# Routed experts: 39 tiles in a ring of three buffers, rounds written out

**Trace summary.** The page is one execution under the profiler, slowest core; times in us unless marked ns, Lnnn a source line. Parts: engine busy times, 40 slices in busy tenths (PEclk is TensorE's granted clock), DMA queues, the critical chain, the costliest instruction groups (busy, mean ns, idle before and its releaser), DMA issues. The chain is left out here.

```text
span 1280.4 us, 18754 instructions
## 1 busy us (share of the span) xinstructions
PE 858.2 (67%) x5850; PEld 470.4 (37%) x5851; DVE 828.7 (65%) x1770; ACT 564.1 (44%) x1077; POOL 308.9 (24%) x417
## 2 busy tenths in 40 slices
PE   4038966979998989983341079904568888733795
PEld 2002312323332322220341079902327565532684
DVE  5078755768877888831874034438449999979346
ACT  2003654567666777783110035502335555521454
POOL 1201633452454222230333700063000000012101
PEclk9556987998998999997665589956778999976897
DMA  3840171073017200003603112120040000000002
GB/s 107 133 65 1 50 123 37 18 142 59 26 35 143 45 27 19 19 26 97 214 1 94 51 46 59 55 56 25 0 156 12 11 12 12 2 3 0 1 2 66
DMA packets 49831, 65.73 MB, mean 51 GB/s; under 512 B 9344, under 2 KB 37632, under 8 KB 48224
## 3 DMA queue, kind: packets, MB, share of 16 engines
q1 hardware_dynamic: 47712, 60.63, 20.2%
q0 software_dynamic: 2048, 4.20, 1.1%
HBM read 36.88 MB, written 24.38 MB: 48 GB/s over the span
## 5 line engine op out<-in xcount | busy, mean ns | idle before, releaser
L545 DVE TENSOR_REDUCE p_max_slots<-p_sq 128x2 f32<-128x1024 f32 (+2 forms) x288 | 341.3, 1221 | 96.6 <-PE p_sq L419 61.5
L609 ACT ACTIVATE p_probs<-p_st 128x512 f32<-128x512 f32 x576 | 301.0, 605 | 187.6 <-PE p_st L451 187.5
L451 PE MATMUL p_st<-p_q_operands,p_k_operands 64*128 64x512 bf16 (+3 forms) x768 | 191.6, 344 | 46.3 <-issue 16.2
L405 PE MATMUL p_sq<-p_k_operands,p_q_operands 56*128 56x512 bf16 (+3 forms) x768 | 180.9, 359 | 60.7 <-DVE p_max_slots L545 42.3
L459 PE MATMUL p_o_ps<-p_probs,p_v_with_ones 128*32 128x512 f32 (+3 forms) x1536 | 164.4, 526 | 0.5 <-POOL p_probs L730 0.5
L730 POOL TENSOR_SCALAR_AFFINE_SELECT p_probs<-p_probs 128x512 f32<-128x512 f32 x128 | 78.9, 635 | 223.3 <-ACT p_probs L609 223.2
L451 PEld LDWEIGHTS p_st<-p_q_operands,p_k_operands 64*128 64x128 bf16 x768 | 51.5, 96 | 193.3 <-DVE p_max_slots L545 75.5
L1544 DVE TENSOR_SCALAR p_band_terms<-p_x 128x1024 bf16<-128x1024 f32 x128 | 79.8, 689 | 30.9 <-ACT p_x L1502 30.9
L1195 ACT ACTIVATE p_hT<-p_h_ps,ln_b 128x128 f32<-128x128 f32 x160 | 45.6, 368 | 109.8 <-PE p_h_ps L1155 109.8
L1475 PE MATMUL p_y_ps<-VP,p_pT 128*128 (+1 forms) x512 | 67.8, 288 | 30.3 <-DVE Y L1579 27.0
L1475 PEld LDWEIGHTS p_y_ps<-VP,p_pT 128*128 128x128 f32 x512 | 63.0, 200 | 52.0 <-issue 45.5
(11 more groups left out here) (211 smaller groups left out, 1389.6 us busy)
## 6 DMA issues: line engine op xcount, KB each, us to landing
heads_out<-p_o_sb SPq DMA_DIRECT2D x32, 256.0 KB, 2.0
qk_parts<-p_split SPq DMA_DIRECT2D x48, 128.0 KB, 2.4
w_all<-in_w SPq DMA_DIRECT2D x2, 2048.0 KB, 15.8
f_w<-in_f_w SPq DMA_DIRECT2D x2, 2048.0 KB, 9.8
sorted_in<-p_zeros SPq DMA_DIRECT2D x1, 2560.0 KB, 10.5
p_xs<-sorted_in SPq DMA_DIRECT2D x40, 64.0 KB, 1.8
sorted_out<-p_y SPq DMA_DIRECT2D x40, 64.0 KB, 1.6
p_q_operands<-qk_parts SPq DMA_DIRECT2D x6, 384.0 KB
```

Source lines behind the costliest of these rows:

```text
L405: mm = pe.matmul(bank[:, m2, at:at + w], Q2[rows, buf, pair, qb * P:(qb + 1) * P], K2[rows, buf, pair, k0:k0 + w], start=(at == 0), stop=n ...
L451: mm = pe.matmul(bank[:, off:off + w], K2[rows, buf, pair, kb * P:(kb + 1) * P], Q2[rows, buf, pair, q0:q0 + w], start=True, stop=True)
L545: dve.tensor_reduce(slots[:, gg % 2, pp:GH:2, at:at + (count - 1) * step + 1:step], sq[item % 2][:, :, :].rearrange("p m (a k) -> p m a k" ...
L609: act.activation(PT[:, n % TILES, 2 * pp + m2, :], st[item % 3][:, :], ACT.Exp, scale=SCALE).then_inc(s_exp, 1)
```

**Old kernel.**

- median of three runs: 1283.45 us
- profiled execution, its own time: 1282.13 us
- its span in the trace: 1280.4 us
- TensorE matmul busy over the span: 858.2 us (67%)
- VectorE busy: 828.7 us (65%)
- ScalarE busy: 564.1 us (44%)
- GpSimd busy: 308.9 us (24%)
- first load of rows in `experts`: 740.7 us from the start
- last addition in `experts`: 834.9 us from the start

**Computes.**

```python
assign = jnp.argmax(x @ centroids.T, axis=1)
order = jnp.argsort(assign)
xs, es = x[order], assign[order]
for e in range(8):
    h = _layernorm(xs, ln_g[e], ln_b[e])
    h = jax.nn.relu(h @ w1[e].T + b1[e])       # 128 -> 512
    ye = xs + h @ w2[e].T + b2[e]              # 512 -> 128
    y = y + jnp.where((es == e)[:, None], ye, 0.0)
out_sorted = alpha * y + (1.0 - alpha) * xs
```

**Change tried.** The ring has three buffers, so `MAXTILES` is 39 and there are 13 rounds of three. The rounds are unrolled in Python instead of looped on the engines. The PSUM banks, two of each kind, now go by the tile's number, since three is odd. Load `i + RING` is still issued after transpose `i` and after store `i - 1`.

```diff
-RING = 4
+RING = 3
 
 MAXTILES = -(-(T + E0 - 1) // RING) * RING
...
         def rounds(eng, body):
-            with eng.Fori(0, ROUNDS - 1) as k:
-                body(k, False)
-            body(ROUNDS - 1, True)
+            for k in range(ROUNDS):
+                body(k, k == ROUNDS - 1)
...
-                pe.transpose(x_ps[r % 2][:, :], xs[:, r % RING, :], ident[:, :]).then_inc(s_tr, 1)
+                pe.transpose(x_ps[i % 2][:, :], xs[:, r % RING, :], ident[:, :]).then_inc(s_tr, 1)
...
-                    mm = pe.matmul(h_ps[r % 2][:, c, :], w1[:, r % RING, c * P:(c + 1) * P], xin[:, r % RING, :],
+                    mm = pe.matmul(h_ps[i % 2][:, c, :], w1[:, r % RING, c * P:(c + 1) * P], xin[:, r % RING, :],
                                    start=True, stop=True)
...
-                    act.wait_ge(s_h, i + 5)
+                    act.wait_ge(s_h, i + 1 + RING)
```

More of the change, by code:

```diff
@@ L1164, in output @@
                 for c in range(FC):
-                    mm = pe.matmul(y_ps[r % 2][:, :], hT[:, r, c, :], W2[:, bass.ds(e, 1), c, :].rearrange("p a d -> p (a d)"),
+                    mm = pe.matmul(y_ps[i % 2][:, :], hT[:, r, c, :], W2[:, bass.ds(e, 1), c, :].rearrange("p a d -> p (a d)"),
                                    start=(c == 0), stop=(c == FC - 1))
@@ L1191, in body @@
                     act.wait_ge(s_y, i + 1)
-                    act.wait_ge(s_h, i + 5)
+                    act.wait_ge(s_h, i + 1 + RING)
                     act.sem_inc(apart["act"], 1)
                     for c in range(FC):
-                        act.activation(hT[:, r, c, :], h_ps[r % 2][:, c, :], ACT.Relu,
+                        act.activation(hT[:, r, c, :], h_ps[i % 2][:, c, :], ACT.Relu,
                                        bias=small[:, bass.ds(e, 1), 2 + c]).then_inc(s_r, 1)
@@ L1207, in scale @@
                 dve.wait_ge(s_tr, i + 1)
-                dve.tensor_scalar(xin[:, r % RING, :], x_ps[r % 2][:, :], small[:, bass.ds(e, 1), 0],
+                dve.tensor_scalar(xin[:, r % RING, :], x_ps[i % 2][:, :], small[:, bass.ds(e, 1), 0],
                                   small[:, bass.ds(e, 1), 1], ALU.mult, ALU.add).then_inc(s_in, 1)
@@ L1225, in body @@
                     dve.wait_ge(s_out[r], 16 * k + 16)
-                    dve.tensor_tensor(y[:, r, :], y_ps[r % 2][:, :], b2[:, bass.ds(e, 1), :].rearrange("p a d -> p (a d)"),
+                    dve.tensor_tensor(y[:, r, :], y_ps[i % 2][:, :], b2[:, bass.ds(e, 1), :].rearrange("p a d -> p (a d)"),
                                       ALU.add).then_inc(s_yo, 1)
```

**After the run.** The edit cost 1.2% of the run time.

| | before | after |
|---|---|---|
| median | 1282.73 us (4 runs, 1281.36 to 1284.49) | 1297.41 us (4 runs, 1293.78 to 1305.27) |
| ratio | | 1.0122, 95% interval 1.0073 to 1.0171 |
| profiled execution | 1282.13 us, span 1280.4 us | 1293.78 us, span 1292.0 us |
| first to last transpose in `experts` | 86.3 us, 40 tiles | 98.6 us, 39 tiles |

The change made the kernel slower by 1.2%. The profiled execution after is the fastest of its four. Its own excess of 11.6 us lies in the routed experts: the first transpose comes 0.8 us earlier (741.7 for 742.5), the last 11.4 us later (840.26 for 828.82), and the gather of the next stage begins 11.0 us later (849.24 for 838.25). The rest of the program adds 0.6 us.

The account below looks back on a forecast made before the run. TensorE was taken to set the pace before, the load chain after: 9.6 us plus 17 turns of 5.15 us reach 97.2 us against 86.3, 10.9 us more. Forecast 1294 us, range 1286 to 1302.

Parts of the forecast that it names:

- The wait on the loads: Routed experts, ring of three: a load behind a store lands 1.2 us after its tile's transpose was due.
- The length of a turn: Routed experts, transpose through addition, store and next load to landing: 5.37 us, less 0.2, taken as 5.15 us per two tiles.
- What writing out is worth: Unrolled rounds: 0.2 us less address work on SyncE and VectorE per two tiles, and no hardware loop turns.
- The rival: Landings and issues on SyncE shorten until TensorE stays full: 80 us to last transpose, kernel near 1277 us; faster chance 0.09.
- Start and end: Routed experts: tile 4 transposed about 9.6 us after tile 0, last tile 97.2 us after it, what follows unchanged.
- The clock: TensorE, waiting a fifth of its time, could leave full speed; no separate size, partly held in the range's upper end.

**Why the prediction was right, and where its terms were off.**

The main cause of the measured outcome: with three buffers for the loaded rows, and each load issued by SyncE behind the store of an earlier tile, load, transpose, products, addition, store and next load form a closed chain of 5.19 us per two tiles (98.6 us over the 38 steps from the first to the last transpose, twice 2.59 us). TensorE alone needs 1.90 us a tile. Giving the loaded rows a fourth buffer, with everything else as after the change, took that stretch from 98.6 to 76.4 us and the kernel to 1269.93 us; issuing the loads two stores earlier, with three buffers, took it to 73.3 us and the kernel to 1267.00 us. The kernel before had a median of 1280.6 us beside them. The kernel after was timed apart from them, at 1297.41 us beside 1282.73 us of the kernel before.

- **The wait on the loads.** The prediction said that the load that had slack in the ring of four would be 1.2 us too late in the ring of three. Measured: in the trace after, 19 of the 38 later transposes wait for their load, 0.98 us on average. Right.
- **The length of a turn.** Forecast 5.15 us per two tiles, measured 5.19 us on average and 5.12 us in a turn without a slow load. That the figures agree so closely is partly luck: the parts were off and cancelled. For the chain with looped rounds the forecast added up 2.44 us from transpose to addition, 0.56 to the store, 0.57 to the load and 1.8 to its landing, 5.37 us, from one turn in the trace before. That turn was a quick one: from the seventh tile on, in the steady part of the stage, the same steps average 2.64, 0.49, 0.69 and 1.80 us, 5.62 in all. The kernel with three buffers and its rounds looped took 5.76 us a turn. Writing out was taken to be worth 0.2 us a turn; between the two kernels with a ring of three it is worth 0.57 us (5.76 to 5.19). In the kernel after the four steps average 2.32, 0.32, 0.37 and 2.14 us: the first three became shorter, the landing longer. (5.37 less 0.2 is 5.17 us; the forecast went on with 5.15, which makes 0.3 us over its 17 turns.)
- **What writing out is worth.** The prediction left the gain at a few tenths of a microsecond per turn and the turns of the loop. Measured with the ring of four kept, it takes 9.4 us off the stage (86.3 to 76.9) and brings the kernel to 1271.87 us. This is the mis-sized term. The reason is in the step that took "busy 39.92 of 40 us" for TensorE's own limit: the same matmuls at the same full clock, written out, follow in 1.95 us a tile instead of 2.22 (means from 780 to 820 us). The Trainium skill, in Perfetto Trace Analysis, Tensor Engine Instruction, says that the profiler estimates the end of a matmul from its size rather than observing it. The trace agrees in so far as the eight matmuls of the first product are given 1.06 us although the next product starts 0.90 us after the first of them did.
- **The rival.** Should landings and issues shorten so much, written out, that TensorE stays full, the prediction priced 80 us and 1277 us for the 39 tiles. In the changed kernel TensorE did not stay full: SyncE's steps became shorter, the landings did not. The price was too high as well, for the same reason as above: with the loads issued two stores earlier TensorE did stay full, and the stretch took 73.3 us.
- **Start and end.** The tile with number 4, the first whose load stands behind a store, was transposed 9.1 us after tile 0 (forecast 9.6), the last tile 98.6 us after it (forecast 97.2), and from the last transpose to the next stage's first gather there are 9.0 us against 9.4 before. What is missing is in the long turns: seven loads landed after 2.8 to 3.4 us instead of the 1.8 forecast, and the turns that end in them took 5.7 to 6.3 us.
- **The clock.** The prediction feared that it could leave full speed (2.4 GHz) when TensorE waits. It was granted at 1.00 from 780 to 820 us, with the engine busy for 31.42 of 40 us, and at 0.91 from 740 to 780 us, where the kernel before had 0.89. So it cost nothing.
- **The time.** Forecast 1294, median 1297.41 us. The profiled execution took 1293.78 us and its stage accounts for its loss. The other three took 1296.59 to 1305.27 us and left no trace, so where they lost more stays open. Slow landings of the loads are a candidate that is only argued: in this chain the delay of a load is passed on.

The net of the ring alone is thus about +22 us on the stage, one tile less included (76.9 to 98.6 written out, 86.3 to 109.4 looped, +23), and that of writing out about -10 us (-9.4 with four buffers, -10.9 with three). The tile that was saved is worth about 1.9 us by TensorE's pace, an estimate; no experiment takes it away by itself.

**What to carry to other kernels.**

When a ring gets shorter, follow each buffer's whole round: from the event that frees it, through everything that the issuing engine does in order before it starts the next load, to the landing. Compare that with the time in which the consumer goes round the ring. Here the buffer was free long before; the store ahead of the load in the same queue was what made three buffers too few. Moving the load forward did at least as well as a fourth buffer (73.3 and 76.4 us for the stretch, 1267.00 and 1269.93 us, with intervals that overlap), and it left more slack for a load that lands late: 4.7 us from issue to use instead of 2.8. And an engine that a profile shows busy without a gap in a loop can still have a tenth to give when its rounds are written out; try that by itself, not together with a smaller ring that hides it.

**What the runs showed of the hardware.**

- A looped body costs TensorE more than the turns of the loop: at a granted clock of 1.00, a tile of the same transpose and 16 matmuls took 2.22 us on average inside the hardware loop, with the tile's number in a register, and 1.95 us written out (780 to 820 us, both with four buffers), though the looped trace shows hardly any idle time. The starts of the matmuls show what the busy time hides. In the eleventh to twentieth tile of these two traces, a start inside a product follows the one before it after a median of 0.11 us in both, but the first product starts 0.23 us after the transpose when looped and 0.11 us when written out, and the second product 0.19 and 0.11 us after the last start of the first. Which instruction between them costs this was not separated.
- SyncE's steps shrink likewise: in one turn each of the two kernels with a ring of three, from the addition to the store 0.47 us looped and 0.32 us written out, from the store to the next load 0.62 and 0.37 us. The issue of a load itself grows: median 344 and 345 ns looped, 432 ns written out.
- Written-out rounds show rare long issues on SyncE, up to 1490, 1520 and 1629 ns in three kernels and 724 ns in the fourth, where the loads in the rounds take 353 ns at most in both looped ones.
- They also show slow landings. Leaving out the first four loads of each kernel, 20 of the 141 loads in the four written-out kernels landed after 2.7 to 3.6 us, where the slowest of 71 in the two looped ones took 2.65 us. The instruction queues moved 82 packets instead of 71 over the program, and 14 or 15 instead of 3 during this stage. Each of the 20 slow loads was under way together with such a packet, as were 39 others that landed after 1.8 to 2.6 us; the 82 loads without one landed within 2.1 us. That the packets cause the delay is not shown by an experiment.
- A load of 64 KB landed in the kernel after within 1.7 to 3.4 us, median 1.9, from the start of its issue. The Trainium skill, in DMA: Bandwidth & Descriptors, Anatomy of one DMA, gives a fixed cost of about 2.0 us for a DMA issued from GpSimd, most of it the receipt of the write. The loads here are issued from SyncE, so they do not test that figure; their median of 1.9 us is near it.
